# Where VectorE makes thirteen sums of the coefficient blocks C in an 8-core GNN step kernel

**Trace summary.** One profiled execution on the slowest core, in us unless ns is written; L12 is line 12 of the kernel. 1 busy time (PEld: TensorE's weight loads), 2 busy tenths in 40 slices (PEclk: granted clock), 3 DMA queues, 4 the chain that ended last, 5 costly groups with the idle time before them and its releaser, 6 DMA issues.

```text
span 67.3 us, 1140 instructions; the slowest of 8 cores (66.1 to 67.3 us)
## 1 busy us (share of the span) xinstructions
PE 63.2 (94%) x392; PEld 54.6 (81%) x392; DVE 48.4 (72%) x130; ACT 29.6 (44%) x62; POOL 23.0 (34%) x60
## 2 busy tenths in 40 slices
PE   5999999999999999999996999999999999999920
PEld 5987568888883897879994788887999999999910
DVE  0263197999892989999999999998664922860640
ACT  5591859455693888949049000222022610630000
POOL 4360047095008888878500001757250000000000
PEclk9999999999999999999999999999999999999999
DMA  0778999510000005500000000000000000000152
GB/s 0 172 134 142 235 350 305 180 41 10 0 5 5 2 0 168 144 0 0 5 0 0 10 0 0 0 0 0 0 0 0 0 0 10 0 0 0 48 186 78
DMA packets 2754, 3.75 MB, mean 56 GB/s; under 512 B 308, under 2 KB 1852, under 8 KB 2748
## 3 DMA queue, kind: packets, MB, share of 16 engines
q1 hardware_dynamic: 2748, 3.68, 19.8%
HBM read 3.15 MB, written 0.53 MB: 55 GB/s over the span
## 4 chain that ended last, share of the span: by engine, by line
PE 76%; DVE 16%; issue 2%; ACT 1%; DVEq 0%
PE ps_acc L414 7%; PE ps_acc L416 7%; PE ps_acc L415 7%; DVE C L722 6%; PE ps_tp L414 6%; PE ps_acc L420 6%; PE ps_tp L415 6%; PE ps_tp L416 6%; PE ps_acc L450 5%; PE ps_acc L455 4%; PE ps_acc L458 4%; DVE L2T_lo L611 4%; PE ps_tp L425 4%; PE ps_tp L434 3%; DVE S_lo L605 2%
## 5 line engine op out<-in xcount | busy, mean ns | idle before, releaser
L346 ACT ACTIVATE S_hi<-S 128x256 fp32r<-128x256 f32 x12 | 5.0, 420 | 17.6 <-DVE S L698 17.6
L414 PE MATMUL ps_acc<-S_hi,L2T_hi 128*128 128x256 f32 x32 | 9.0, 281 | 0.0
L415 PE MATMUL ps_acc<-S_lo,L2T_hi 128*128 128x256 f32 x32 | 9.0, 280 | 0.0
L416 PE MATMUL ps_acc<-S_hi,L2T_lo 128*128 128x256 f32 x32 | 9.0, 280 | 0.0
L605 DVE TENSOR_TENSOR S_lo<-S,S_hi 128x256 fp32r<-128x256 f32 (+1 forms) x14 | 6.7, 477 | 0.5 <-ACT S_hi L346 0.5
L414 PEld LDWEIGHTS ps_acc<-S_hi,L2T_hi 128*128 128x128 f32 x32 | 6.0, 188 | 0.2 <-issue 0.2
L416 PEld LDWEIGHTS ps_acc<-S_hi,L2T_lo 128*128 128x128 f32 x32 | 6.1, 191 | 0.0
L415 PEld LDWEIGHTS ps_acc<-S_lo,L2T_hi 128*128 128x128 f32 x32 | 6.0, 188 | 0.0
L283 POOL TENSOR_SCALAR gated_q<-q,gate 128x256 f32<-128x256 f32 x4 | 1.9, 478 | 11.4 <-DVE q L688 11.4
L246 POOL TENSOR_TENSOR odd<-odd,odd_term 128x128 f32<-128x128 f32 x9 | 5.2, 582 | 0.8
L420 PE MATMUL ps_acc<-const-bfloat16-1.0 128*128 128x128 bf16 x36 | 4.5, 310 | 0.8 <-PEq L873 0.8
(11 more groups left out here) (155 smaller groups left out, 173.6 us busy)
## 6 DMA issues: line engine op xcount, KB each, us to landing
NT_sb<-adjT_rows SPq DMA_DIRECT2D x3, 256.0 KB, 6.8
N_sb<-adj_rows SPq DMA_DIRECT2D x3, 192.0 KB, 7.1
xs<-x_rows SPq DMA_DIRECT2D x2, 256.0 KB, 7.8
G<-b_kept SPq DMA_DIRECT2D x1, 512.0 KB, 4.9
out<-y SPq DMA_DIRECT2D x4, 128.0 KB, 1.9
N_sb<-adj_column SPq DMA_DIRECT2D x1, 256.0 KB, 3.5
N_sb<-adj_row SPq DMA_DIRECT2D x1, 192.0 KB, 4.6
cols<-columns SPq DMA_DIRECT2D x1, 67.0 KB, 2.2
```

Source lines behind the costliest of these rows:

```text
L346: nc.scalar.activation(S_hi[(s + 1) % 2][:, t], S[:, t], ACT.Copy).then_inc(S_hi_set, 1)
L414: nc.tensor.matmul(o, a[0], b[0], start=start, stop=False)
L415: nc.tensor.matmul(o, a[0], b[1], start=False, stop=False)
L416: return nc.tensor.matmul(o, a[1], b[0], start=False, stop=stop)
```

**Old kernel.**

| what | us or share |
|---|---|
| median of 3 runs | 68.91 (68.81 to 69.64) |
| the profiled execution, its time | 69.14 |
| its span on the slowest core (all cores: 66.1 to 67.3) | 67.3 |
| PE (TensorE) busy | 63.2, 94% |
| DVE (VectorE) busy | 48.4, 72% |
| ACT (ScalarE) busy | 29.6, 44% |
| POOL (GpSimd) busy | 23.0, 34% |
| sums of C from R alone, L722, 16 of them | 5.0, mean 372 ns |
| chain that ended last: PE, DVE, issue | 76%, 16%, 2% |

**Computes.**

```python
def _L0_gnn_ref(x, adj_mx, alpha_train, w, d, fc_in_w, fc_in_b, vt):
    h = jnp.einsum('bnd,ed->bne', x, fc_in_w) + fc_in_b
    alph = jax.nn.sigmoid(alpha_train)[:, None]
    d_clamped = jnp.clip(d, 0.0, 1.0)
    w_eff = w * d_clamped @ w.T
    dt = jnp.float32(SPATIAL_SCALE / N_STEPS)      # 1/8

    def euler_step(h, _):
        ax = jnp.einsum('nm,bmd->bnd', adj_mx, h)
        f = alph * 0.5 * (ax - h) + h @ w_eff - h + x0   # x0 is the input x of this function
        return (h + dt * f, None)
    h, _ = jax.lax.scan(euler_step, h, None, length=N_STEPS)   # 8 steps
    return h
h = jnp.maximum(_layernorm(x, axis=-1), 0.0)       # x is (16, 512, 128), adj (512, 512)
x = x + _L0_gnn_ref(h, adj, ...)
```

**Modification.** The 24 sums of C on VectorE stay the same in number and size; thirteen of them that read only R's powers are made at other places of its program. The counts for which other engines wait are adjusted.

```diff
-FR_READ = (4, 8)
+FR_READ = (11, 21)
...
             add_diag(N0_sb[:, T - 1, :], 0, column_in, N_ready[0])
+            dve.wait_ge(dt_ident_set, 1)
+            dve.wait_ge(R_set, 2)
+            add_c(in_turn(r_terms(0, 1, 2), r_terms(2, 1, 2), r_terms(4, 1, 2), r_terms(6, 1)))
             dve.wait_ge(gate_set, 1)
             mt_low(0)
             n_low(0)
-            dve.wait_ge(dt_ident_set, 1)
             dve.wait_ge(R_set, 4)
             add_fr(0)
...
             normalize(0)
             b_times_r(1, GIANT)
+            add_c(in_turn(r_terms(0, 3, 4), r_terms(2, 3, 4), r_terms(4, 3)) + r_terms(0, 5))
             add_fr(1)
             x0_low(0)
-            add_c(in_turn(r_terms(0, 1), r_terms(2, 1)))
             first_s(0)
...
             z_low(0)
-            add_c(in_turn(r_terms(0, 2, 3, 4, 5, 6, 7), r_terms(2, 2, 3, 4, 5), r_terms(4, 1, 2, 3), r_terms(6, 1)))
+            add_c(r_terms(2, 5) + r_terms(0, 6, 7))
             assert added[0] == C_COMPLETE
             x0T_low(0)
             dve.wait_ge(C_hi_set, 1)
             lo_part(C_lo[:, 0], C[:, 0], C_hi[:, 0]).then_inc(C_lo_set, 1)
```

**After the run.** The kernel now needs 1.3% less time.

The changed kernel takes 0.9868 of the time of before, with a 95% interval of 0.9841 to 0.9894. Of 69.1 us (the median of 20 runs of before in this comparison) that is 0.91 us less, with 0.73 to 1.10 as its bounds. The median of its own 20 runs is 68.49 us (67.78 to 69.51). The profiled execution took 68.15 us, with a span of 66.4 us on the slowest core and 65.6 to 66.4 over all cores.

What follows compares the result with a forecast made beforehand. TensorE's own work was taken to bound the kernel apart from one hole ahead of C's products; 68.91 us less 0.75 for that hole gave 68.15 us, range 67.8 to 68.7.

Steps and rivals of the forecast that it cites:

- the only hole in the middle of TensorE's work: TensorE between step 0's last product and the first with C: idle time that closes, 0.7 to 0.8 us long.
- VectorE's block of fourteen sums: VectorE ahead of C's low half: 4.42 us from 30.20; three sums, about 0.9 us, stay, C whole near 31.2.
- the slow start of the product behind it: TensorE's second product with C: follows the first after 0.34 us instead of the 0.23 usual at this size.
- Nothing more: TensorE behind the hole: its own work bounds there, so closing the hole, 0.75 us, is the whole gain.
- The new places: VectorE's idle times: seven sums, 1.5 us in 2.15; six, 1.3 to 1.9 in 1.26, up to 0.6 late.
- The other side: VectorE's seven early sums run at 1.09 us beside GpSimd, first low halves slip, time 69.5 us; no separate chance given.

**Why the prediction was right, and where it was off.**

**The cause.** The prediction said that the only hole in the middle of TensorE's work is the one ahead of the first product with C, that VectorE's block of fourteen sums makes it, and that the change closes it. This is what happened, and it is the main cause of the measured 0.91 us. The time from the last matmul of step 0 to the second with C fell from 1.16 to 0.35 us on the median core (0.80 us between the two slowest ones). Moving either the seven or the six sums alone closed the hole on all eight cores. Their ratios, 0.9865 and 0.9863, are those of the whole gain, but with intervals of 0.009 to either side they would not show it without the traces. Filling the old place again under the changed kernel brought a hole of 1.20 us and a ratio of 1.0078.

**The size.** The forecast was 0.75 us less than the 68.91 us of three runs before (68.16, written as 68.15), from a hole of 0.7 to 0.8. The rows gave 0.70 for the hole and 0.11 for the slow start of the product behind it, 0.81 in all, and the measured total of 0.91 us (0.73 to 1.10) holds that. So the term was a little small. The ratio puts the changed kernel at 68.19 us (0.9868 of 69.1), and that it comes within 0.04 of the forecast is in part luck: the starting value was 0.19 too low and the gain 0.16 too small. The change of 1.3% lies, as forecast, within 2%.

**"Nothing more".** The prediction said that behind the hole TensorE's own work bounds, so that nothing more comes. It held for the waits: after the first 15 us TensorE has no idle time left on any core. It left out that this work itself has two lengths. Steps 1 to 3 take about 16.24 or 16.84 us on a core, and the longer one was seen on four of eight cores in the profile before and on one after. The kernel's time shows little of these 0.60 us, since it is the time of the slowest core, and that was one of the longer ones in both profiles. With six matmuls put into the hole of the old kernel six cores were of the longer kind, with the same six in the changed kernel one, and the two kernels were 0.10 us apart, 0.07 of it a rest of the hole. The 0.1 us between 0.81 and 0.91 lies inside the interval; whether the longer steps have a part in it was not shown.

**The new places.** The seven sums ahead of VectorE's first low half (MT_lo) were forecast at 1.5 us and took 1.48 (6.00 to 7.48), inside the idle time there. The six behind the products for the bias were forecast at 1.3 to 1.9 and took 1.57. The prediction let the sums behind them, which read TensorE's FR products, slip by up to 0.6 us and said that no product of TensorE would be late for it. That is what two of eight cores show. On the slowest core VectorE ended the six at 20.94 and waited 0.34 us more for TensorE. On core 3 of the kernel after, no wait is left; these are rows of TensorE (PE) and VectorE (DVE) there:

```profile
20.07 1.02 PE L434 MATMUL ps_tp<-R,mats 128*128 128x512 f32 x2
20.27 1.58 DVE L722 SCALAR_TENSOR_TENSOR C<-R,C 128x128 f32<-128x128 f32 x6
21.78 0.28 DVE L722 SCALAR_TENSOR_TENSOR C<-ps_tp,dt_ident 128x128 f32<-128x128 f32 x1
...
22.57 0.68 DVE L608 SCALAR_TENSOR_TENSOR x_lo<-normed,x_hi 128x512 fp32r<-128x512 f32 x1
...
23.96 0.49 PE L414 MATMUL ps_st<-MT_hi,x_hi 128*128 128x512 f32 x1
```

On the cores where VectorE waits it starts 0.04 us behind the end of L434; here it starts 0.69 behind (21.78 less 21.09), so the slip is 0.65 us, and 0.33 on core 1. The low half of x0 ends at 23.25, and TensorE starts its products with it at 23.96 without a hole. With thirteen sums added to the old kernel at these places, and none taken away, the ratio was 1.0008 (0.9979 to 1.0037).

**The other side.** The strongest way to a slower kernel was that the early sums run at 1.09 us each, like one sum of before. They ran at 0.28 on every core, while GpSimd had nothing to do: it idles from 4.9 us to 8.1, as its rows in the kernel after show (core 7):

```profile
3.82 1.11 POOL L230 TENSOR_TENSOR diag_blocks<-ident,diag 128x128 f32<-128x128 f32 x3 [1.47 <-DVE diag L750]
8.11 0.45 POOL L252 TENSOR_TENSOR NT_sb<-NT_sb,diag_blocks 128x128 f32<-128x128 f32 x1 [3.17 <-DMA NT_sb<-adjT_rows]
```

The price of 1.09 was seen only where a sum stood beside one long add of GpSimd, and that add stands elsewhere. It also lengthened the block that made the hole: the sum behind the slow one started 1.02 us after it (31.99 to 33.01, core 0), not 0.20 as in a row that nothing disturbs. That is 0.82 us of the block's 4.42, more than the 0.70 us of the hole. By this estimate GpSimd's add placed elsewhere could have closed the hole too; no run tried it.

**What to carry to other kernels.**

Work in front of a deadline costs only while it misses it: find the one hole of the bounding engine, see whose block of work ends there, and count how much of the block has to go. Here, on the slowest core, 0.7 us had to go and 3.4 us were moved, and either half would have done. Before moving work into idle time, look also at what the other engines do there, since the price of an instruction in one place is not its price in another.

**What the runs showed of the hardware.**

**Two paces of TensorE at one granted clock.** Steps 1 to 3 are 144 matmuls of 128x256. On a core they start on average either 0.1134 to 0.1136 or 0.1178 us apart, so that steps 1 to 3 take about 16.24 or 16.84 us from first to last start. The granted clock is 1.00 of the 2.4 GHz level there in both cases. TensorE's timeline of the kernel after, five starts in a row on core 0 and then on core 7, with the third and fourth left out:

```profile
56.05 0.28 PE L414 MATMUL ps_st<-S_hi,L2T_hi 128*128 128x256 f32 x1
56.16 0.28 PE L415 MATMUL ps_st<-S_lo,L2T_hi 128*128 128x256 f32 x1
...
56.50 0.28 PE L415 MATMUL ps_st<-S_lo,L2T_hi 128*128 128x256 f32 x1
...
56.03 0.28 PE L414 MATMUL ps_acc<-S_hi,L2T_hi 128*128 128x256 f32 x1
56.15 0.28 PE L415 MATMUL ps_acc<-S_lo,L2T_hi 128*128 128x256 f32 x1
...
56.50 0.28 PE L415 MATMUL ps_st<-S_lo,L2T_hi 128*128 128x256 f32 x1
```

Four gaps make 0.45 us on core 0 and 0.47 on core 7. C comes late in four kernels (before; before with thirteen sums added at the new places; before with six matmuls put into the hole; changed with the old place filled again) and early in four (changed; either half of the change alone; changed with the same six matmuls). The slower pace was found on 24 of 32 cores of the late ones and on 5 of 32 of the early ones. In step 0, ahead of the products with C, it is rare in both: 6 of 32 cores and 5 of 32. Where C comes early every core keeps the pace of its step 0; where C comes late, 19 cores that were at 0.113 in step 0 go on at 0.118 behind the products with C, and one goes the other way. It is not the idle time that makes it: with six matmuls in the hole it was still 6 of 8. What does was not found. The Trainium skill, "TensorE: Matmul & The Clock Gate", section "Wait — 56ns, not 53.3ns?", puts the spacing of back-to-back matmuls at the upper clock at the columns over 2.4 GHz and about 2.5 ns. Worked out from that page, 256 columns would be an estimated 109 ns. The trace has 113 and 118 ns, each matmul with a weight load of its own (392 of each on the page of the profile), so neither pace agrees, and the measurement decides.

**One slow sum.** Of VectorE's sums in the kernel before, half took 278 ns or less on core 0, four 372 to 550, and one 1092; with the seven moved alone the longest was 1104 (core 1), and among the spare sums in the changed kernel 1098 (core 6). The longest one goes with the moment at which GpSimd adds its own part to C. In all kernels but the changed one and the changed one with six more matmuls, eight sums or more, spare ones counted, stand in front of C's low half. On 47 of the 48 cores of these six kernels one of them takes 1092 to 1106 ns: it begins 0.19 to 0.20 us behind the start of that add and ends 0.15 to 0.16 us behind its end. On the 48th the last sum had begun before the add. GpSimd's timeline of the kernel before:

```profile
31.79 1.14 POOL L279 TENSOR_TENSOR C<-C,odd 128x384 f32<-128x384 f32 x1
```

In the kernel after, core 7, the last sum had begun at 30.45 when this add began at 30.81, and the longest sum was 439 ns. The same holds for the changed kernel with six more matmuls: no sum starts beside the add, and none is longer than 0.5 us. That the sum waits for the add is read from this coincidence, and no run moved the add by itself. The Trainium skill, "GPSIMD Engine Reference", section "1. Specifications", says that GpSimd shares its SBUF interfaces with VectorE and contends with instructions that have two SBUF inputs, and the sums and the add have two each; these traces agree with it.
